# Probabilities and values as scaled 16-bit pairs in the attention product of a one-core layer kernel

### What does this kernel compute?

```python
xn = layernorm(x)                                   # (2, 1024, 512)
q = rope(xn @ Wq.T)                                 # 32 heads of 128
c_kv = xn @ Wdk.T
k = interleave(rope(xn @ Wkr.T), c_kv @ Wupk.T)     # 8 key heads of 128
v = c_kv @ Wupv.T                                   # 8 key heads of 128
attn = softmax(causal(q @ k.T / sqrt(128)))         # float32
x = x + (attn @ v) @ Wo.T + (silu(xn @ W_gate.T) * (xn @ W_up.T)) @ W_down.T
```

### What was edited?

The probabilities are scaled by 8192 and split into two float16 parts. v is stored in the first stage as one float32 array instead of a pair. VectorE takes the largest magnitude of each v group there; near the end of the stage these are reduced over tiles, sent through DRAM to every partition and reduced again, which gives a scale per key head. In the second stage v arrives as float32, ScalarE writes its scaled high part and VectorE the remainder, both float16, in 16 rounds of 128x1024 elements. The scale is taken out again where the product with v is copied out. The model that makes the orders of the engines has the two new steps.

```diff
@@ orders of the engines
+def values_split(kind, n, j):
+    if kind == "Q" and n == 2:
+        return [("act", "VH", 0, 0, 1.1, 0.1), ("dve", "VL", 0, 0, 1.15, 0.1)]
+    if kind == "S" and n % TB == TB // 2 and j == 0 and n // TB + 1 < B * KVH:
+        return [("act", "VH", n // TB + 1, 0, 1.1, 0.1), ("dve", "VL", n // TB + 1, 0, 1.15, 0.1)]
+    return []
@@ buffers
-        pT = sb("pT", 3 * KB, [P, 4, 2, 512], F32R)
+        pT = sb("pT", 3 * KB, [P, 4, 2, 512], F16)
-        v_sb = [sb(f"v_sb{e}", (131 + 68 * e) * KB, [P, 2, TB, DH], F32R) for e in range(2)]
+        v16 = [sb(f"v16_{e}", (131 + 4 * e) * KB, [P, 2, TB, DH], F16) for e in range(2)]
+        v32 = sb("v32", 199 * KB, [P, TB, DH])
@@ load_v
-            if ge >= 2:
-                sp.wait_ge(o_done, (ge - 1) * TB)
-            sp.dma_start(v_sb[ge % 2][:].bitcast(F32),
-                         scr["v"][ge % KVH // 4, :, :, ge // KVH * TB:ge // KVH * TB + TB,
-                                  ge % 4 * DH:ge % 4 * DH + DH]).then_inc(v_loaded[ge % 2], 16)
+            wait(sp, v_split, ge)
+            sp.dma_start(v32[:], scr["v"][ge % KVH // 4, :, ge // KVH * TB:ge // KVH * TB + TB,
+                                          ge % 4 * DH:ge % 4 * DH + DH]).then_inc(v_loaded, 16)
@@ first stage, store of v
-                        sp.dma_start(scr["v"][v, :, :, c * CT + t], stage[:, s].bitcast(F32)).then_inc(stored[s], 16)
+                        sp.dma_start(scr["v"][v, :, c * CT + t], stage32[:, s, HI]).then_inc(stored[s], 16)
@@ first stage, VectorE, for each v group in place of the remainder
+            def values_top(c, n):
+                ...
+                nc.vector.tensor_reduce(v_tops[:, c * CT + t, 4 * v:4 * v + 4],
+                                        ring[n % RING][:].rearrange("p (h d) -> p h d", h=4), AX.X, ALU.max,
+                                        apply_absolute_value=True).then_inc(emptied, 1)
@@ second stage, ScalarE
-                    nc.scalar.activation(pT[:, t % 4, HI], ptb[t % 2][:], ACT.Copy).then_inc(pT_hi, 1)
+                    nc.scalar.activation(pT[:, t % 4, HI], ptb[t % 2][:], ACT.Copy, scale=P_SCALE).then_inc(pT_hi, 1)
+                elif kind == "VH":
+                    act.wait_ge(v_loaded, 16 * n + 16)
+                    if n == 0:
+                        act.wait_ge(scale_ready, 4)
+                    if n >= 2:
+                        act.wait_ge(o_done, (n - 1) * TB)
+                    g = n % KVH
+                    nc.scalar.activation(v16[n % 2][:, HI], v32[:], ACT.Copy, scale=v_scale[:, g:g + 1])\
+                        .then_inc(v_hi, 1)
@@ second stage, VectorE
-                    nc.vector.tensor_tensor(pT[:, t % 4, LO], ptb[t % 2][:], pT[:, t % 4, HI].bitcast(F32),
-                                            ALU.subtract).then_inc(pT_split, 1)
+                    nc.vector.scalar_tensor_tensor(pT[:, t % 4, LO], ptb[t % 2][:], P_SCALE, pT[:, t % 4, HI],
+                                                   ALU.mult, ALU.subtract).then_inc(pT_split, 1)
+                elif kind == "VL":
+                    dve.wait_ge(v_hi, n + 1)
+                    g = n % KVH
+                    nc.vector.scalar_tensor_tensor(v16[n % 2][:, LO], v32[:], v_scale[:, g:g + 1], v16[n % 2][:, HI],
+                                                   ALU.mult, ALU.subtract).then_inc(v_split, 1)
@@ second stage, TensorE
-                            pe.wait_ge(v_loaded[e % 2], e // 2 * 16 + 16)
+                            pe.wait_ge(v_split, e + 1)
                     pe.wait_ge(pT_split, t + 1)
                     for x, y in PASSES:
-                        mm = nc.tensor.matmul(ob[:], v_sb[e % 2][:, x, j], pT[:, t % 4, y],
+                        mm = nc.tensor.matmul(ob[:], v16[e % 2][:, x, j], pT[:, t % 4, y],
```

More of the change, by code:

```diff
@@ L71 @@
 SHORT = 6 * P
+P_SCALE = 8192.0
+V_TOP = 16384.0
+TINY = 1e-25
 def unit_kv(n):
@@ L148, in is_last @@
     return kind == "PV" and j == key_blocks(n) - 1
-URGENT = {"T": 0, "PV": 0, "W": 0, "NORM": 0, "INV": 1, "QL": 1, "EXP": 2, "S": 2, "Q": 3}
+URGENT = {"T": 0, "PV": 0, "W": 0, "NORM": 0, "INV": 1, "QL": 1, "EXP": 2, "S": 2, "Q": 3, "VH": 4, "VL": 4}
 def rank(kind, n):
@@ L186, in product_needs @@
         return [("pool", "NORM", n, GRP - 1)] + [("dve", "T", *t) for t in tiles[-2:-1]]
-    return [("dve", "T", n, j)] + ([("dve", "W", n - 1, 0)] if j == 0 and n else [])
+    return [("dve", "T", n, j)] + ([("dve", "W", n - 1, 0)] if j == 0 and n else []) + \
+        ([("dve", "VL", n // TB, 0)] if j == 0 and n % TB == 0 else [])
 def q_part(kind, n):
@@ L240, in orders @@
             note(pe_free, "pe", None)
-            chain = followers(*event)
-            if chain:
-                note(pe_free + 0.2, "ready", chain)
+            for chain in (followers(*event), values_split(*event)):
+                if chain:
+                    note(pe_free + 0.2, "ready", chain)
         for e in engines:
@@ L299, in program @@
         hT = sb("hT", 73 * KB, [P, 2, 2, 512], F32R)
-        pT = sb("pT", 3 * KB, [P, 4, 2, 512], F32R)
+        stage32 = sb("stage32", 19 * KB, [P, RING, 2, 512])
+        pT = sb("pT", 3 * KB, [P, 4, 2, 512], F16)
         oT = sb("oT", 19 * KB, [P, 2, 512], F32R)
@@ L323, in program @@
         qtab = sb("qtab", 123 * KB, [P, 2, S])
-        v_sb = [sb(f"v_sb{e}", (131 + 68 * e) * KB, [P, 2, TB, DH], F32R) for e in range(2)]
+        v16 = [sb(f"v16_{e}", (131 + 4 * e) * KB, [P, 2, TB, DH], F16) for e in range(2)]
+        v32 = sb("v32", 199 * KB, [P, TB, DH])
+        every_top = sb("every_top", 203 * KB, [P, P, KVH])
+        v_tops = sb("v_tops", 207 * KB, [P, B * TB, KVH])
+        v_top = sb("v_top", 207 * KB + 512, [P, KVH])
+        v_scale = sb("v_scale", 207 * KB + 544, [P, KVH])
+        o_scale = sb("o_scale", 207 * KB + 576, [P, KVH])
         wq = sb("wq", 139 * KB, [P, 2, 2, KC, DH], F32R)
@@ L385, in program @@
         k_loaded = [sem(f"k_loaded{e}") for e in range(2)]
-        v_loaded = [sem(f"v_loaded{e}") for e in range(2)]
+        v_loaded = sem("v_loaded")
+        tops_ready = sem("tops_ready")
+        tops_stored = sem("tops_stored")
+        tops_loaded = sem("tops_loaded")
+        scale_ready = sem("scale_ready")
+        v_hi = sem("v_hi")
+        v_split = sem("v_split")
         wq_loaded = [sem(f"wq_loaded{x}") for x in range(2)]
@@ L508, in early_rest @@
                              scr["xT"][1, :, m - 5].rearrange("p k s -> p (k s)")).then_inc(opening_loaded, 16)
+            elif m == 8:
+                sp.wait_ge(tops_ready, 1)
+                sp.dma_start(scr["tops"], v_top[:]).then_inc(tops_stored, 16)
+            elif m == 10:
+                sp.wait_ge(tops_stored, 16)
+                sp.dma_start(every_top[:].rearrange("p a h -> p (a h)"),
+                             scr["tops"].rearrange("(o a) h -> o (a h)", o=1).broadcast_to([P, P * KVH]))\
+                    .then_inc(tops_loaded, 16)
             elif m == MB - 1:
@@ L528, in begin_heads @@
             load_wo_a(sp, 1)
-            load_v(sp, 1)
             sp.wait_ge(q_done, AHEAD)
@@ L724, in chunk @@
                         dst = cT[:, HI, n - G_CT]
+                    elif n < G_V:
+                        dst = stage[:, s, HI]
                     else:
-                        dst = stage[:, s, HI]
+                        dst = stage32[:, s, HI]
                     nc.scalar.activation(dst, ring[n % RING][:], ACT.Copy).then_inc(hi_ready, 1)
@@ L825, in projections @@
                         continue
+                    if n >= G_V:
+                        values_top(c, n)
+                        if c + 1 < CHUNKS:
+                            next_norm(c + 1, n - G_V)
+                        continue
                     dst = xT[:, :, n - G_XT] if n < G_CT else cT[:, :, n - G_CT] if n < G_KR else stage[:, n % RING]
@@ L831, in projections, with top_of_all, value_scales @@
                         keys_lo(c, TURNS - 1)
-                    if n >= G_V and c + 1 < CHUNKS:
-                        next_norm(c + 1, n - G_V)
+            def values_top(c, n):
+                t, v = (n - G_V) // 2, (n - G_V) % 2
+                wait(dve, hi_ready, c * SPLITS + split_no(n))
+                nc.vector.tensor_reduce(v_tops[:, c * CT + t, 4 * v:4 * v + 4],
+                                        ring[n % RING][:].rearrange("p (h d) -> p h d", h=4), AX.X, ALU.max,
+                                        apply_absolute_value=True).then_inc(emptied, 1)
+            def top_of_all():
+                wait(dve, emptied, CHUNKS * GROUPS)
+                nc.vector.tensor_reduce(v_top[:], v_tops[:].rearrange("p t h -> p h t"), AX.X, ALU.max)\
+                    .then_inc(tops_ready, 1)
+            def value_scales():
+                wait(dve, tops_loaded, 16)
+                nc.vector.tensor_reduce(v_top[:], every_top[:].rearrange("p a h -> p h a"), AX.X, ALU.max)\
+                    .then_inc(scale_ready, 1)
```

(33 more changed lines are left out.)

### What did one profiled run look like?

How to read it: one execution, slowest core, us unless ns; L and a number is a source line. 1 busy time by engine, 2 the same in 40 slices (tenths; PEclk the granted TensorE clock), 3 DMA queues, 4 the chain that set the end, 5 groups by cost and what they waited for, 6 DMA issues and landing times.

```text
span 2348.3 us, 33501 instructions
## 1 busy us (share of the span) xinstructions
PE 2312.7 (98%) x11776; PEld 1958.1 (83%) x11776; DVE 1485.8 (63%) x3630; ACT 1133.4 (48%) x2220; POOL 953.1 (41%) x803
## 2 busy tenths in 40 slices
PE   8999999998999999999999999999999999999998
PEld 6888888876888888888888888888888888888877
DVE  5453444435667676767676677767666767676765
ACT  3544535254444454545454445445444545454544
POOL 3010010103545454545454454545454545454542
PEclk9999999999999999999999999999999999999999
DMA  7766767797131313031212243221313131313010
GB/s 258 267 235 217 280 218 275 266 320 278 37 108 45 108 37 111 33 117 50 104 45 99 81 162 102 97 100 45 108 46 108 37 109 36 117 42 112 28 52 21
DMA packets 107814, 288.43 MB, mean 123 GB/s; under 512 B 8832, under 2 KB 41600, under 8 KB 96640
## 3 DMA queue, kind: packets, MB, share of 16 engines
q1 hardware_dynamic: 105536, 282.10, 34.8%
q10 hardware_dynamic: 2112, 4.19, 0.5%
HBM read 202.38 MB, written 83.89 MB: 122 GB/s over the span
## 4 chain that ended last, share of the span: by engine, by line
PE 87%; DVE 4%; DMA 3%; issue 3%; ACT 2%; POOL 1%; DVEq 0%; ACTq 0%
PE ob L1170 17%; PE scores L1144 16%; PE qb L1124 14%; PE ob L1185 13%; PE ptb L1156 10%; PE ring L889 7%; PE ring L906 6%; DMA ff_raw<-in_ffw 3%; PE down L915 3%; PE ring L941 2%; DVE pT L1084 1%; ACT long_prob L1024 1%; ACT ff_w L671 1%; DVE q_sin L1079 0%; DVE q_sin L1078 0%
## 5 line engine op out<-in xcount | busy, mean ns | idle before, releaser
L1039 ACT ACTIVATE pT<-ptb 128x512 fp32r<-128x512 f32 x576 | 335.6, 594 | 460.6 <-PE ptb L1156 458.1
L1170 PE MATMUL ob<-pT,v_sb 128*128 128x512 f32 x1728 | 477.4, 403 | 0.0
L1084 DVE TENSOR_TENSOR pT<-ptb,pT 128x512 fp32r<-128x512 f32 x576 | 390.5, 688 | 93.3 <-ACT pT L1039 89.6
L1009 POOL TENSOR_TENSOR q_cos<-q_cos,q_sin 128x512 f32<-128x512 f32 x124 | 160.4, 1293 | 528.9 <-DVE q_cos L1080 528.9
L1003 POOL TENSOR_TENSOR long_prob<-long_prob,rinv 128x384 f32<-128x384 f32 (+3 forms) x256 | 304.5, 1201 | 172.0 <-DVE rinv L1102 171.9
L1124 PE MATMUL qb<-xT,wq 128*128 128x512 f32 x1488 | 366.7, 390 | 0.0
L1003 POOL TENSOR_TENSOR short_prob<-short_prob,rinv 128x512 f32<-128x512 f32 (+3 forms) x256 | 278.1, 1094 | 187.4 <-DVE rinv L1102 184.6
L1170 PEld LDWEIGHTS ob<-pT,v_sb 128*128 128x128 f32 x1728 | 306.4, 189 | 48.0 <-DVE pT L1084 0.2
L1144 PE MATMUL scores<-kT,late_qT 128*128 128x384 f32 (+3 forms) x1536 | 343.7, 359 | 0.8 <-POOL late_qT L1013 0.8
L1124 PEld LDWEIGHTS qb<-xT,wq 128*128 128x128 f32 x1488 | 278.2, 188 | 57.9
L1024 ACT ACTIVATE long_prob<-long_prob,nmax 128x384 f32<-128x384 f32 (+3 forms) x256 | 205.2, 802 | 173.1 <-DVE nmax L1061 170.6
(11 more groups left out here) (102 smaller groups left out, 2994.1 us busy)
## 6 DMA issues: line engine op xcount, KB each, us to landing
wq<-w_parts SPq DMA_DIRECT2D x126, 512.0 KB, 3.7
w_parts<-stage SPq DMA_DIRECT2D x32, 1024.0 KB, 4.9
ff_raw<-in_ffw SPq DMA_DIRECT2D x56, 384.0 KB, 3.8
k_parts<-stage SPq DMA_DIRECT2D x128, 128.0 KB, 2.4
v_parts<-stage SPq DMA_DIRECT2D x32, 512.0 KB, 3.6
w_raw<-in_wqo SPq DMA_DIRECT2D x32, 512.0 KB, 5.9
kT<-k_parts SPq DMA_DIRECT2D x32, 512.0 KB, 6.0
v_sb<-v_parts SPq DMA_DIRECT2D x16, 1024.0 KB, 8.4
```

What stands on the lines that cost most here:

```text
L1039: nc.scalar.activation(pT[:, t % 4, HI], ptb[t % 2][:], ACT.Copy).then_inc(pT_hi, 1)
L1084: nc.vector.tensor_tensor(pT[:, t % 4, LO], ptb[t % 2][:], pT[:, t % 4, HI].bitcast(F32), ALU.subtract).then_inc(pT_split, 1)
L1170: mm = nc.tensor.matmul(ob[:], v_sb[e % 2][:, x, j], pT[:, t % 4, y], start=(j == 0 and (x, y) == (HI, HI)), stop=(is_last(kind, n, j) and ...
```

### How long did it take before?

| what | value |
|---|---|
| median of 3 runs | 2351.15 us (2350.67 to 2352.33) |
| profiled execution, its own time | 2350.06 us |
| its span | 2348.3 us |
| TensorE matmul busy | 2312.7 us, 98% |
| VectorE busy | 1485.8 us, 63% |
| ScalarE busy | 1133.4 us, 48% |
| GpSimd busy | 953.1 us, 41% |
| share of TensorE in the chain that ended last | 87% |
| product with v (L1170) in that chain | 17% |

### What did the forecast say?

The prediction took TensorE's own pace to bound the kernel where the change acts. From 2351 us it took 22 for faster matmul steps, added 2 for splits of v and took 1 for halved stores: 2330 us, range 2316 to 2345.

### What happened to the run time?

The kernel needs nearly the same time, 0.24% less.

The kernel with the change takes 2344.56 us (median of 10 runs, 2342.66 to 2346.23), against 2350.93 us for the kernel before in the same comparison (10 runs). The ratio is 0.9976, with a 95% interval of 0.9967 to 0.9985, so the change makes the kernel faster, by 6.4 us between the medians and by 5.6 us as the ratio has it. The profiled execution took 2343.28 us and its span is 2341.5 us.

A forecast was written before the change was run, and what follows sets the result against it.

The forecast's parts named there:

- splits of v: On ScalarE and VectorE: 16 splits, some 1.2 to 1.4 us each, can hold up a probability tile; 2 us allowed.
- faster steps of the 1728 matmuls: In the product with v: 16-bit operands shorten the step between matmuls in 576 tiles of three; 22 us saved.
- making the scales in the first stage: In the first stage: the prediction gave this work no term; only the halved stores of v were counted there.
- halved stores of v: In the first stage: halved stores of v free the queues for the feed-forward weights; 1 us back.
- TensorE sets the time where the change acts: At the product with v: TensorE's own pace sets the time; it waits for VectorE's half only 6.8 us, 17 times.
- new waits: On TensorE: what the change does to ScalarE and VectorE matters little unless it makes new waits; no separate size.
- The step of a matmul has 14 to 20 ns that are not streaming: PV matmuls take 227 to 233 ns each, 512 columns alone 213 ns; most of the surplus should go, 22 us.
- the neighbours: At the product with v: only two thirds to three quarters counted, since every tile begins and ends beside 32-bit work.
- The surplus is the load of 32-bit weights: On TensorE: 128-column score matmuls take 120 ns against 53 ns, taken as 32-bit weight load, which 16-bit weights should shrink.
- The first stage changes only by its stores: In the first stage: the only term counted was halved stores of v, 1 us back.
- The way to the other side: At the product: surplus stays with 16-bit operands, each of 16 splits stalls TensorE about half a microsecond; 2359 us, slower 0.07.

### Why was the prediction right in direction and wrong in size?

The main cause of the measured outcome is this: with 16-bit operands the product of the attention with v saves 17.9 us on TensorE, which sets the time, and new work on VectorE takes back 11 us of it in two places where TensorE waits for it. Put back to 32 bits alone, the product makes the kernel 1.0052 of the one before instead of 0.9976. With the 16-bit product, but without the last 14 of the 16 splits of v and with constant scales, it takes 0.9929. Each of these readings is good to about 4 us.

The forecast was 2330 us with a range of 2316 to 2345; measured were 2344.6 us, inside the range at its very edge, and the gain was 6.4 us where 21 were forecast. The sum, term by term:

| term | forecast, us | measured, us | by |
|---|---|---|---|
| faster steps of the 1728 matmuls | -22 | -17.9 | the product put back to 32 bits |
| splits of v | +2 | +6.1 (14 of 16) | the last 14 splits left out |
| making the scales in the first stage | 0 | +5.4 | constant scales |
| halved stores of v | -1 | not seen | see below |
| sum | -21 | -6.4 | |

That the measured terms add up to the very difference of the medians is in part luck, given how far each is good. Two terms failed: the splits of v were priced at a third of what they cost, and the making of the scales was put at nothing.

**TensorE sets the time where the change acts.** Right for the product itself: TensorE is 98% busy in both kernels, and its waits for a probability tile stayed at 7 us. The exception that the prediction made, new waits, is what came in two other places.

**The step of a matmul has 14 to 20 ns that are not streaming, and two thirds to three quarters of it goes, 22 us.** The size was near, 17.9 us, though the working had a slip: at 0.70 us for three matmuls, 0.06 us less in each of 576 tiles is 35 us and not 31, and two thirds to three quarters of that are 23 to 26 us. From one PV matmul to the next the traces show 230 ns before and 216 ns after in the middle of a run (medians of the starts), against 213 ns for 512 columns at 2.4 GHz. The Trainium skill, TensorE: Matmul & The Clock Gate, section "Wait — 56ns, not 53.3ns?", gives N ÷ 2.4 GHz plus about 2.5 ns, 215.7 ns at 512 columns; the 16-bit matmuls here agree with 216 ns, while the 32-bit ones take 230 ns. The 14 ns between them would be 24 us over 1728 matmuls. That the net is less depends on the neighbours, for which the prediction allowed only in a round figure. Set against the kernel before by matching starts, from the last matmul ahead of the run to the second behind it, a run of three PV matmuls between transposes gains 47 ns (median of 97), one between two pieces of a query gains 4 ns (median of 47).

**The surplus is the load of 32-bit weights.** Wrong as far as it was tested; that the gain came near the forecast without this reason holding is luck. With half the weight columns, the 32-bit product took the same time (ratios 1.0056 and 1.0052) though one load fell from 189 to 135 ns. The cause had been read from matmuls of 128 columns that take 120 ns each; what bounds those short ones does not have to be what delays long ones. The Trainium skill, same page, section "Weight-path perf modes — Fast Weight Load (FWL) and DoubleRow", says that weight loads become faster where there are 128 of them and the type is not FP32. The trace agrees, 189 to 98 ns, but the kernel with 64 weight columns shows a shorter load that gives the product no time at 512 columns. What the surplus is stays open.

**The 16 splits of v cost 2 us.** This is one of the two terms that failed. VectorE's half takes 1.79 us, not 1.4: the price was twice that of a 512-column instruction that reads PSUM, for one that reads SBUF, scales by a value per partition and writes 16 bits. The order of the engines, worked out with 1.15 us for it, puts it ahead of a row maximum. TensorE then waits 0.46 to 0.47 us at 15 of the 16 splits, 7.0 us in the trace, and leaving 14 splits out gave 6.1 us. The 2 us had no working behind them; the prediction named a stall of half a microsecond at each split, but only in its account of the other side. That VectorE has 35% idle time over the kernel says nothing of this place.

**The first stage changes only by its stores.** This is the other failed term: the making of the scales was left out of the sum. The diff puts the last reduction over 1024 elements and three small instructions, 2.5 us, in VectorE's queue ahead of the last feed-forward blocks. TensorE waited 3.3 us, and a stretch at 1.2 GHz followed, then another at 572 us, where the attention part opens. With the same instructions moved behind the last block, where VectorE would have waited 3.2 us, the kernel was 4.7 us faster. In the profiled executions the two kernels differ by 3.5 us up to the first matmul of the heads, 2.6 us of it at the matmul that waited, and by 1.2 us in the opening behind it, where the clock stood at 0.51 and at 0.78; so a good half was the wait and the rest went with the clock.

**The halved stores give 1 us.** Open. The moved data fell from 288.43 to 272.18 MB. At the matmul that starts at 521 us in the kernel before, late in the first stage, the kernel after was 2.6 us ahead, but the six other kernels with the same stores stood between 1.7 us ahead and 1.5 us behind there, so no gain can be told from noise.

**The way to the other side** named stalls of half a microsecond at each split of v. These stalls came, at 0.46 us; what it had wrong was that the 16-bit pace would not come.

### What carries over to other kernels?

Where TensorE is the limit and its order is fixed, price each new instruction on another engine by what that engine owes TensorE next, and by a row of the same form: a share of 63% busy hides neither 1.8 us in front of a row maximum nor 2.5 us in front of the last block of a stage. One-time preparation belongs where its engine already waits. The 16-bit pair is worth 0.0076 of this kernel in the same number of matmuls, and the kernel with the four scale instructions moved behind the last feed-forward block, 0.9956 against 0.9976, shows that one such place can be had back without leaving out work.

### What did the runs show of the hardware?

- From one matmul of 512 columns to the next, 32-bit operands take 230 ns and 16-bit ones 216 ns, with either 128 or 64 stationary columns in 32 bits.
- Three 16-bit matmuls between 32-bit query matmuls gain 4 ns, between transposes 47 ns. Three steps of 216 ns in place of 230 ns would gain 42 ns, so between query matmuls nearly all of it is lost.
- A split of 128x1024 from SBUF takes VectorE 1791 ns (scaled, 16-bit remainder) where a plain float32r remainder of the same size takes 1225 ns (L917 of the kernel after) and ScalarE's scaled 16-bit copy 1137 ns:

```profile
L917 DVE TENSOR_TENSOR stage<-w_raw,stage 128x1024 fp32r<-128x1024 f32 x32 | 39.2, 1225 | 79.1 <-ACT stage L719 79.1
L1171 DVE SCALAR_TENSOR_TENSOR v<-v,v_scale,v 128x1024 f16<-128x1024 f32 x16 | 28.7, 1791 | 0.0
L1118 ACT ACTIVATE v<-v,v_scale 128x1024 f16<-128x1024 f32 x16 | 18.2, 1137 | 0.0
```

- After 3.31 us without a matmul, the granted clock stood at 0.53 in the 3.6 us that followed. In the kernel with constant scales, without that wait, it stood at 1.00 there.
